# Projections of a state-space scan: row loads and products run one time tile further ahead, and the last part of a time step moves into the next one

## What was changed

TensorE makes the x and z products of tile t+2 in step t (before: t+1), part 1 of them and the turn of tile t+3 behind the dt product. ScalarE splits tile t+2 in step t, still between the B/C copies and xd, copies the turned rows of tile t+3, and takes the convolution's Tanh ahead of the Exp. VectorE starts a step with half a convolution, and the rest of softplus, dt and dt*xc of tile t (tail) run in step t+1, ahead of that step's la; silus comes directly behind la. SyncE runs loads four tiles ahead of the stores. xd becomes double buffered, and three tiles of the later scan are allocated after this stage. A wait on carry keeps the split from overwriting rows that the convolution still needs.

```diff
--- before.py
+++ after.py
@@ -744,9 +744,6 @@
 
 
         count_ctx.close()
-        ring = sb("ring", [P, 4, KT, ROWG], F32, scan_ctx)
-        idx_stage = sb("idx_stage", [P, 4, KT], U32, scan_ctx)
-        sel32 = sb("sel32", [P, 2, KT, P], F32, scan_ctx)
 
         bc3 = sb("bc3", [3 * 2 * S, NP], BF16, scan_ctx)
         esel = sb("esel", [3 * 2 * S, 2 * S, P], BF16, scan_ctx)
@@ -782,7 +779,7 @@
             res = sb("res", [3 * 2 * S, T], F32, c)
             mid = sb("mid", [3 * 2 * S, T], BF16, c)
             dtl = sb("dtl", [R, T], F32, c)
-            xd = sb("xd", [P, 2, T], F32, c)
+            xd = sb("xd", [P, 2, 2, T], F32, c)
             ua = sb("ua", [P, 2, T], F32, c)
             wa = sb("wa", [P, 2, T], F32, c)
             la = sb("la", [P, 2, T], F32, c)
@@ -810,15 +807,15 @@
                         sp.dma_start(to[:, :], io[of].rearrange("(c p) -> p c", p=P),
                                      allow_slow_non_contiguous=True).then_inc(m["pw_loaded"], 16)
                     sp.dma_start(alog[:, :, :], io["A_log"].rearrange("(c p) s -> p c s", p=P)).then_inc(m["pw_alog"], 16)
-                    for t in range(NTT + 2):
+                    for t in range(NTT + 4):
                         if t < NTT:
                             u = t % 2
                             if t >= 2:
                                 sp.wait_ge(m["xsT_done"], ONE + t - 1)
                             sp.dma_start(xs[:, u, :, :], hs_d[t * T:(t + 1) * T, :].rearrange("(b p) f -> p b f", p=TQ)
                                          ).then_inc(xs_loaded[u], 16)
-                        if t >= 2:
-                            n = t - 1
+                        if t >= 4:
+                            n = t - 3
                             for src, dst, done, stored, k in ((sz, sz_d, "sz_ready", "st_sz", n), (xc[:, (n - 1) % 2, :, :], xc_d, "xc_ready", "st_xc", n),
                                                               (dtv, dt_d, "dt_ready", "st_dt", n), (dtx, dtx_d, "dtx_ready", "st_dtx", n)):
                                 sp.wait_ge(m[done], ONE + k)
@@ -842,6 +839,8 @@
 
                     def split_xz(t):
                         act.wait_ge(m["xz_done"], ONE + t + 1)
+                        if t >= 2:
+                            act.wait_ge(m["carry"], ONE + t - 1)
                         act.copy(xp[:, t % 2, :, 3:3 + T], psX[:, 0:2, 0:T]).then_inc(m["xp_ready"], 1)
                         act.copy(zh[:, t % 2, :, :], psX[:, 2:4, 0:T]).then_inc(m["zh_ready"], 1)
                         act.activation(thz[:, t % 2, :, :], psX[:, 2:4, 0:T], ACT.Tanh).then_inc(m["thz_ready"], 1)
@@ -849,6 +848,8 @@
                     copy_in(0)
                     split_xz(0)
                     copy_in(1)
+                    split_xz(1)
+                    copy_in(2)
 
                     def conv_tanh(t):
 
@@ -860,18 +861,18 @@
                         act.wait_ge(m["bc_done"], ONE + t + 1)
                         act.copy(bc3[:, t * T:(t + 1) * T], psD[0:96, 0, 0:T]).then_inc(m["bc_hi"], 1)
                         act.copy(dtl[:, :], psD[0:R, 1, 0:T]).then_inc(m["dtl_copied"], 1)
-                        if t + 1 < NTT:
-                            split_xz(t + 1)
+                        if t + 2 < NTT:
+                            split_xz(t + 2)
                         act.wait_ge(m["dtp_done"], ONE + t + 1)
                         for cc in range(2):
-                            ins = act.activation(xd[:, cc, :], psD[:, cc, 0:T], ACT.Identity, bias=dtb[:, cc:cc + 1])
+                            ins = act.activation(xd[:, t % 2, cc, :], psD[:, cc, 0:T], ACT.Identity, bias=dtb[:, cc:cc + 1])
                         ins.then_inc(m["xd_ready"], 1)
-                        if t + 2 < NTT:
-                            copy_in(t + 2)
+                        if t + 3 < NTT:
+                            copy_in(t + 3)
+                        if t + 1 < NTT:
+                            conv_tanh(t + 1)
                         act.wait_ge(m["abs_ready"], ONE + t + 1)
                         act.activation(ua[:, :, :], la[:, :, :], ACT.Exp, scale=-1.0).then_inc(m["exp_ready"], 1)
-                        if t + 1 < NTT:
-                            conv_tanh(t + 1)
                         act.wait_ge(m["w_ready2"], ONE + t + 1)
                         act.activation(la[:, :, :], wa[:, :, :], ACT.Ln).then_inc(m["ln_ready"], 1)
 
@@ -904,7 +905,8 @@
                         dve.wait_ge(m["xp_ready"], ONE + t + 1)
                         if t >= 1 and cc == 0:
 
-                            link(dve.tensor_copy(xp[:, u, :, 0:3], xp[:, 1 - u, :, T:T + 3]))
+                            dve.tensor_copy(xp[:, u, :, 0:3], xp[:, 1 - u, :, T:T + 3]).then_inc(m["carry"], 1)
+                            dve.wait_ge(m["carry"], ONE + t)
                             dve.wait_ge(m["xc_ready"], ONE + t)
                         link(dve.tensor_scalar(cv[:, cc, :], xp[:, u, cc, 0:T], cw[:, cc, 0:1], cb[:, cc:cc + 1],
                                                ALU.mult, ALU.add))
@@ -937,37 +939,42 @@
                                                  ).then_inc(m["xc_ready"], 1)
 
                     silus(0)
+
+                    def tail(t):
+                        dve.wait_ge(m["ln_ready"], ONE + t + 1)
+                        link(dve.tensor_tensor(ua[:, :, :], la[:, :, :], ua[:, :, :], ALU.subtract))
+                        if t >= 1:
+                            dve.wait_ge(m["st_dt"], ONE + 16 * t)
+                            dve.wait_ge(m["st_dtx"], ONE + 16 * t)
+                        dve.scalar_tensor_tensor(dtv[:, :, :], xd[:, t % 2, :, :], 0.0, ua[:, :, :], ALU.max, ALU.add
+                                                 ).then_inc(m["dt_ready"], 1)
+                        dve.wait_ge(m["dt_ready"], ONE + t + 1)
+                        dve.tensor_tensor(dtx[:, :, :], dtv[:, :, :], xc[:, t % 2, :, :], ALU.mult).then_inc(m["dtx_ready"], 1)
+
                     for t in range(NTT):
-                        u = t % 2
-
                         tt = slice(t * T, (t + 1) * T)
+                        if t + 1 < NTT:
+                            conv(t + 1, 0)
                         dve.wait_ge(m["bc_hi"], ONE + t + 1)
                         link(dve.tensor_tensor(res[:, :], psD[0:96, 0, 0:T], bc3[:, tt], ALU.subtract))
                         link(dve.tensor_copy(mid[:, :], res[:, :]))
                         dve.tensor_copy(bc3[32:64, tt], mid[32:64, :])
                         dve.tensor_tensor(bc3[64:96, tt], res[64:96, :], mid[64:96, :], ALU.subtract).then_inc(m["bc_used"], 1)
                         if t + 1 < NTT:
-                            conv(t + 1, 0)
+                            conv(t + 1, 1)
+                        if t >= 1:
+                            tail(t - 1)
 
                         dve.wait_ge(m["xd_ready"], ONE + t + 1)
-                        dve.scalar_tensor_tensor(la[:, :, :], xd[:, :, :], -1.0, xd[:, :, :], ALU.mult, ALU.max).then_inc(m["abs_ready"], 1)
+                        dve.scalar_tensor_tensor(la[:, :, :], xd[:, t % 2, :, :], -1.0, xd[:, t % 2, :, :], ALU.mult, ALU.max
+                                                 ).then_inc(m["abs_ready"], 1)
                         if t + 1 < NTT:
-                            conv(t + 1, 1)
+                            silus(t + 1)
                         dve.wait_ge(m["exp_ready"], ONE + t + 1)
                         dve.tensor_scalar(wa[:, :, :], ua[:, :, :], 1.0, None, ALU.add).then_inc(m["w_ready2"], 1)
                         dve.wait_ge(m["w_ready2"], ONE + t + 1)
                         link(dve.scalar_tensor_tensor(ua[:, :, :], wa[:, :, :], 1.0, ua[:, :, :], ALU.subtract, ALU.subtract))
-                        if t + 1 < NTT:
-                            silus(t + 1)
-                        dve.wait_ge(m["ln_ready"], ONE + t + 1)
-                        link(dve.tensor_tensor(ua[:, :, :], la[:, :, :], ua[:, :, :], ALU.subtract))
-                        if t >= 1:
-                            dve.wait_ge(m["st_dt"], ONE + 16 * t)
-                            dve.wait_ge(m["st_dtx"], ONE + 16 * t)
-                        dve.scalar_tensor_tensor(dtv[:, :, :], xd[:, :, :], 0.0, ua[:, :, :], ALU.max, ALU.add
-                                                 ).then_inc(m["dt_ready"], 1)
-                        dve.wait_ge(m["dt_ready"], ONE + t + 1)
-                        dve.tensor_tensor(dtx[:, :, :], dtv[:, :, :], xc[:, u, :, :], ALU.mult).then_inc(m["dtx_ready"], 1)
+                    tail(NTT - 1)
 
                 @block.tensor
                 def _(pe):
@@ -1001,9 +1008,10 @@
                     project(0, 0)
                     project(0, 1)
                     turn(1)
+                    project(1, 0)
+                    project(1, 1)
+                    turn(2)
                     for t in range(NTT):
-                        if t + 1 < NTT:
```

(16 more changed lines are left out.)

## The computation

```python
xz = xs @ in_proj_w.T                       # rows in sorted order, [n, 256] -> [n, 512]
xc, z = jnp.split(xz, 2, axis=-1)
xp = jnp.pad(xc, ((K - 1, 0), (0, 0)))      # K = 4
xc = sum((xp[k:k + n] * conv_w[:, k] for k in range(K))) + conv_b
xc = jax.nn.silu(xc)
dbc = xc @ x_proj_w.T                       # 16 columns for dt, 16 for B, 16 for C
dt = jax.nn.softplus(dbc[:, :DT_RANK] @ dt_proj_w.T + dt_proj_b)
Bm = dbc[:, DT_RANK:DT_RANK + D_STATE]
Cm = dbc[:, DT_RANK + D_STATE:]
# the scan that follows reads dt, dt * xc, xc, silu(z), Bm and Cm
```

## Where the time went without the edit

| | |
|---|---|
| median of three runs | 5965.18 us |
| the profiled execution: its own time | 5977.19 us |
| the profiled execution: its span | 5975.4 us |
| mean granted TensorE clock over the span | 0.832 of full speed |
| this stage: first turn of rows to last dtx | 517.2 to 833.3 us |
| B/C product of tile 0 / of tile 13 starts | 538.0 / 812.3 us |
| busy in 640 to 720 us (80 us): PE, DVE, ACT | 57.9, 56.3, 40.3 us |
| granted clock in 640 to 720 us | 0.82 |

### Profiler output for the unedited kernel

How to read it: one execution, slowest core, us unless ns; L and a number is a source line. 1 busy time by engine, 2 the same in 40 slices (tenths; PEclk the granted TensorE clock), 3 DMA queues, 4 the chain that set the end, 5 groups by cost and what they waited for, 6 DMA issues and landing times. The chain is left out here.

```text
span 5975.4 us, 115981 instructions
## 1 busy us (share of the span) xinstructions
PE 4262.3 (71%) x22039; PEld 2731.7 (46%) x22040; DVE 3702.4 (62%) x9379; ACT 2553.5 (43%) x6574; POOL 3410.4 (57%) x3545
## 2 busy tenths in 40 slices
PE   6824758888888888878885488567776676676774
PEld 6722224444444444544554477534444444444442
DVE  8875657888888888888883677443333333333334
ACT  1154457777777777777772577300000000000000
POOL 0012027777777777777772010077777777777774
PEclk9756779999999999999997799766677767767776
DMA  2223334444444444443445111133333333333334
GB/s 72 69 76 98 108 125 111 115 120 121 121 121 121 120 122 122 121 122 106 119 110 165 31 50 44 64 106 107 106 107 106 107 106 106 107 107 106 106 107 146
DMA packets 292117, 627.63 MB, mean 105 GB/s; under 512 B 65089, under 2 KB 175901, under 8 KB 291902
## 3 DMA queue, kind: packets, MB, share of 16 engines
q0 software_dynamic: 170032, 475.60, 29.3%
q1 hardware_dynamic: 121998, 150.93, 7.7%
HBM read 548.92 MB, written 77.37 MB: 105 GB/s over the span
## 5 line engine op out<-in xcount | busy, mean ns | idle before, releaser
L1058 POOL DMA_INDIRECT ring<-row_d,idx_stage x1812 | 1760.8, 972 | 899.7 <-issue 495.8
L2071 POOL DMA_INDIRECT ring<-row_d,idx x1612 | 1526.6, 947 | 764.4 <-issue 490.1
L2156 PE MATMUL psAcc<-ring,sel 128*128 x3424 | 1421.2, 561 | 631.8 <-SPq L2102 536.6
L2156 PEld LDWEIGHTS psAcc<-ring,sel 128*128 128x128 f32 x3424 | 841.6, 270 | 1211.1 <-issue 1081.4
L2136 DVE TENSOR_TENSOR acc<-acc,psAcc 128x260 f32 x856 | 364.1, 425 | 1289.7 <-PE psAcc L2156 1267.4
L1168 PE MATMUL psAcc<-wrow,sel 128*128 128x260 f32 x3616 | 1006.0, 401 | 0.6 <-DVE wrow L1155 0.6
L2083 ACT COPY idx<-src_tbl 128x2 uint32 (+1 forms) x806 | 154.3, 192 | 1880.1 <-SPq L2107 1854.5
L1168 PEld LDWEIGHTS psAcc<-wrow,sel 128*128 128x128 f32 x3616 | 631.4, 191 | 235.6 <-DVE wrow L1155 144.7
L1376 PE MATMUL psY<-hc,ident 128*128 128x448 f32 x896 | 463.2, 599 | 223.9 <-DVE hc L1321 223.5
L1155 DVE TENSOR_TENSOR wrow<-ring,psW 128x780 f32<-128x780 f32 (+2 forms) x900 | 620.3, 689 | 0.3 <-ACT psW L1148 0.3
L1068 ACT ACTIVATE square<-iota_b,dst_tbl 128x128 bf16<-128x128 bf16 x1820 | 580.7, 392 | 0.0
(11 more groups left out here) (339 smaller groups left out, 5633.7 us busy)
## 6 DMA issues: line engine op xcount, KB each, us to landing
ring<-row_d,idx_stage POOLq DMA_INDIRECT x1812
ring<-row_d,idx POOLq DMA_INDIRECT x1612
xg<-in_x SPq DMA_DIRECT2D x14, 896.0 KB, 7.1
row_d<-rg SPq DMA_DIRECT2D x7, 924.0 KB, 4.8
row_d<-acc SPq DMA_DIRECT2D x7, 910.0 KB
h_d<-hg SPq DMA_DIRECT2D x7, 896.0 KB, 8.8
hrow<-h_d SPq DMA_DIRECT2D x7, 896.0 KB, 5.0
xs<-hs_d SPq DMA_DIRECT2D x14, 448.0 KB, 4.9
```

The source lines that it names most:

```text
L1058: pool.indirect_dma_start(ring[:, u, t, :], None, row0_d, bass.IndirectOffsetOnAxis(idx_stage[:, u, t:t + 1], 0)).then_inc(gathered[u], 16)
L2071: pool.indirect_dma_start(ring1[:, u, t, :], None, row1_d, bass.IndirectOffsetOnAxis(idx1[:, u, t:t + 1], 0)).then_inc(gathered1[u], 16)
L2156: ins = pe.matmul(psAcc[:, p, 0:ROW], sel1[:, p, t, :], ring1[:, dyn(chunk % SLOTS1, 1), t, :].rearrange("p a r -> p (a r)"), start=(t == ...
```

## Measured

The edit cost 0.52% of the run time.

The changed kernel takes 6001.0 us (median of four runs, 5994.2 to 6001.6) where the kernel before took 5965.1 us: 1.0052 times, with a 95% interval of 1.0035 to 1.0070, so 0.5% or about 31 us slower by the ratio (21 to 42 us by its interval); the two medians stand 36 us apart. The prediction of 5996 us held.

A forecast was written before the change was run, and what follows sets the result against it. Bound: the chain from one B/C product to the next, no engine full. 13 steps at about 2.2 us more (29 us), start some 7 later, 5 back: 31 us more, 5996 us; 5966 to 6026 in 8 of 10 cases.

The forecast's parts named there:

- From the end of B/C and dt_in to the end of xd: Stage step, products, split and xd behind B/C: 13.3 us where it was 10.5, the split waiting for a later product part.
- The row wait of 2.15 us: Wait for loaded rows between the B/C product and xd's end: the change takes its 2.15 us away.
- From the end of xd to the next B/C product: VectorE's work up to xc: la, sz and xc are left, 3.3 us, so 4.3 us less.
- the wait for the sz store: The sz store, now issued behind the late dtx: may add half a microsecond.
- The B/C and dt_in products: TensorE after idling nearly 8 us: 6.1 us at the lower clock level in place of 3.4, making the step 22.9 us.
- The two other ways that were named: TensorE's clock: high over the idle, ending near 5952 us, or low into part 0 too, 6030; no separate chances given.
- The clock did not stay high over the idle stretch: Strongest way to the other side: TensorE's clock stays high, step 20.1 us, time near 5952 us; no separate chance given.
- Nor did it stay low into the x and z product: TensorE's clock stays low into part 0 of the products too: 6030 us; no separate chance given.
- The sum over the stage: 13 steps at about 2.2 us more, 29 us; start some 7 us later; 5 back: 31 us more.
- the later start: Tile 0 starts some 7 us later, because tile 1's product and split stand ahead of it.
- The step without a split: The step of the stage in which ScalarE has no split: gives 5 us back.
- the step at the high clock: The whole step with B/C at 3.4 us and VectorE's 3.3: 20.1 us.

## Review

### Why the prediction was right

The forecast was 5996 us, slower, and the kernel took 6001.0 us, 1.0052 times the kernel before. The kernel was made to work further ahead: x and z products two tiles ahead in place of one, the end of a tile's softplus put off into the next step. The main cause of the outcome: this look-ahead shortened one half of a time step and lengthened the other, because ScalarE still splits the x and z products of the tile ahead before it takes xd, and these products now end behind the dt product; the sz store, issued behind the late dtx, holds the step at nearly the same length by itself (24.1 us with the split moved, 23.9 with both in place). With both removed, the split behind xd and the sz and xc stores issued ahead of dt and dtx, the kernel took 5919.9 us, 0.9920 times the kernel before, where the change as made was at 1.0052. With only the split moved it took 5996.7 us, with only the stores moved 5986.0 us: each of the two hid most of what the other would have given.

The longer wait also leaves TensorE idle for nearly 9 us in each step, and its next products then run at the lower clock level. One steady step came out 2.7 us longer in the B/C and dt_in products, 2.7 longer from them to the end of xd (the input of softplus, copied out of PSUM), and 2.9 shorter from there to the next B/C product.

Point by point, in one step of the steady state (before 21.36 us, after 23.93 us, from one B/C product to the next):

- From the end of B/C and dt_in to the end of xd, the forecast was 13.3 us where it had been 10.5. Measured: 13.2 against 10.5 (684.91 to 698.11 after, 667.72 to 678.17 before). This held. The row wait of 2.15 us that the change did take away had stood in this piece, and the new order of the products cost more than that.
- From the end of xd to the next B/C product, 4.3 us less were forecast, because a half convolution, wa and ua no longer stand between la and xc. Measured: 2.9 less (4.7 against 7.6; the next B/C product starts at 702.85 after, at 685.80 before). The order of the work was right; the term that was mis-sized is the wait for the sz store, put at half a microsecond. It was 1.1 to 1.6 us in nine of the steps and 3.4 us in the step that has no split, 15.7 us over the stage. The wait for the store ends some 7 us after dtx does. With sz and xc stored a step earlier, ahead of dt and dtx, the wait was gone and the kernel 15 us faster (5986.0 us). The next B/C product of the kernel before:

```profile
685.80 1.74 PE L1011 MATMUL psD<-xc,bcT 128*96 128x448 f32 x4 [0.67 <-DVE xc L936]
```

- The B/C and dt_in products were forecast to fall to the lower of TensorE's two levels, since the engine would idle nearly 8 us ahead of them: 2.7 us more a step. Measured: an idle stretch of 8.9 us, and 6.0 us in place of 3.3; over the 13 steps the pair took 75.3 us in place of about 44. That the idle stretch does this is shown by filling it: with nine products of no use in each step the granted clock over 200 us of the stage rose from 0.78 to 1.00, the pair took 3.3 us, and the kernel took 5979.5 us instead of 6001.0 (1.0020 times the kernel before in place of 1.0052). "TensorE: Matmul & The Clock Gate" of the Trainium skill says in its section on what is actually happening that "the default state is throttled, and activity releases the throttle"; the traces agree, 0.78 against 1.00.
- The two other ways that were named did not come. The clock did not stay high over the idle stretch (that would have been 5952 us); it did so only once the stretch was filled with work. Nor did it stay low into the x and z product behind B/C and dt_in (6030 us): that took 3.27 us, as before.
- The sum over the stage was 29 us for 13 steps, 5 back because one of them has no split, and 7 for the later start: 31. In the trace the 13 steps took 22.6 us more (forecast: 24), the start 6.2 more (forecast: 7), and the last tile 2.4 less (no term): 26.4. The step without a split took 19.9 us where the steady ones took 23.7 or so, 3.8 back in place of 5; VectorE waited 3.4 us for the store in it. The first step is shorter than the steady ones (20.35 us): VectorE has no sz store to wait for there, ScalarE loads no activation table within the split (1.28 us in a steady step), and B/C and dt_in take 0.6 us less. In the last tile dt_in and the dt product took 1.74 us each in place of 2.85 and 3.09, though the idle stretch ahead of B/C was as long as before (10.7 against 11.0 us).
- In the working, the parts from B/C to xd add up to 13.2 us and the step at the high clock to 20.0, not 13.3 and 20.1; it changes nothing. That the sum meets the 31 us of the ratio so closely is partly luck: the store wait was put too low, the step without a split too high, and the interval of the ratio alone is 21 us wide.
- The medians differ by 10 us more than the stage did in the traces. Nothing shows that the change caused this rest: moving the three tiles of the scan behind the stage, alone on the kernel before, gave 1.0004 times (0.9994 to 1.0014). It is within the scatter of runs and traces, and more than that is not shown.

What the forecast did not say is that the two bounds lay so close together. It priced the split on the chain and the store as an extra; in fact moving the split alone gained 4 us, which the intervals do not tell from nothing, and both together 81.

### What to carry to other kernels

When the look-ahead of a pipeline is made deeper, go through each engine's in-order list and ask what now stands ahead of the step's urgent item and waits for a producer that has moved back: here a split for the tile after next stood ahead of xd. Then look for the second bound: putting the end of a step off moves its stores too, and every store queued behind them, down to the buffer that the next step wants to overwrite. Change both together before judging either, since one alone can show next to nothing.

### What the runs showed of the hardware

- More work made the kernel faster: nine products without use in each step, 7 us of TensorE's time, took about 20 us off 6001 with the granted clock at 1.00 in place of 0.78. With 17 of them they stood in the way of the step's own work, and the kernel took 6023.4 us.
- Idle stretches of 2 us could be followed by the lower level in this stage, but their length alone does not settle it. In the kernel before, a wait of 2.0 us ahead of the x and z products was followed by eight matmuls in 6.28 us in place of 3.27, while waits of up to 1.93 us ahead of B/C were followed by 1.74 us, the upper level, in all 12 steps that had one. In the kernel with the split and the stores moved, the same idle stretch of 2.79 us was followed by either level:

```profile
548.99 6.28 PE L995 MATMUL psX<-xsT,inT 128*128 128x448 f32 x8 [2.04 <-ACT xsT L841]
```

```profile
623.40 1.74 PE L1021 MATMUL psD<-xc,bcT 128*96 128x448 f32 x4 [2.79 <-DVE xc L940]
...
655.76 3.23 PE L1021 MATMUL psD<-xc,bcT 128*96 128x448 f32 x4 [2.79 <-DVE xc L940]
```

- A store took longer when another transfer was issued just before it. SyncE issued the sz store 2.4 us after dtx began (668.68 to 671.05), and VectorE's wait for it ended at 676.77, 5.7 us after the issue; dt, dtx and a load of rows, 448 KB each, were issued in the 2.4 us before it. In the last step but one no rows are left to load, and the wait ended 3.8 us after the issue (832.16 to 835.98). "DMA: Bandwidth & Descriptors" of the Trainium skill says, on queues, rings and completion order, that each DMA engine takes a queue's descriptors in ring order, but that a later one may finish its write before an earlier one. The 5.7 against 3.8 us agree with the order; no run here tells a queue from transfers that share the engines. That the wait went when sz was issued a step earlier shows nothing on this, as the whole issue moved.
